# Mamba's prologue: ScalarE weighs the second expert's rows of ten groups, VectorE adds them in one operation a group, and the loads get seven places

## The chip, the cores and the metric

The kernel runs on one core of a Trainium2 chip. The metric is device time in microseconds of one execution; a change is judged by the median of a few executions. Engines are named as in the profile: PE is TensorE, DVE is VectorE, ACT is ScalarE, POOL is GpSimd, SP is SyncE, whose queue issues most of the DMA.

## What is computed

A "macaron" block over 32 sequences of 256 tokens with 128 features each: half a mixture of experts, two Mamba passes (forward and on the flipped sequence), half a mixture of experts again. Every token goes to its two best of eight experts. The part that this change touches is the end of the first mixture of experts, where each token's residual takes up its two experts' outputs.

```python
x = x + 0.5 * moe(layernorm(x))          # top 2 of 8 experts, weights by softmax over the two
x = x + mamba1(layernorm(x)) + mamba2(flip(layernorm(x)))
x = x + 0.5 * moe(layernorm(x))
```

## The kernel before, in words

The 8192 tokens lie in SBUF as `X`, 64 tiles of 128 tokens by 128 features in float32. Four tiles make a group, so there are 16 groups, and group g is also pair g of sequences in the Mamba part. The expert outputs of the first mixture lie in DRAM (`token_outputs`, called `yt` in the code), two rows of 128 features a token; `wt[:, k, tile]` holds the weight of expert k for each token, the factor 0.5 included.

After the last expert output is stored, **the prologue of Mamba** begins. It does three things on five engines, each of which works its own list in order.

1. **Combining.** SP's `load_early(g)` (lines 359 to 361) fetches the 512 KB of group g into one of `Y_BUFS` = 3 places, which lie in `wd_sb` (the down weights, not needed until the second mixture). The load of group g waits until group g - 3 has been combined. DVE's `combine_early(g)` (line 803) waits for the load and calls `combine`: four operations "row of expert 0 times its weight plus X", a wait for their end (`comb_first`), then four such operations for expert 1, the last of which counts up `comb_done`.
2. **Preparing the first unit.** DVE takes statistics of group 0 (`layernorm(0)`), POOL makes the scale and shift from them, ACT normalises (`normalise(0)`), PE transposes, ACT copies (`normT(0)`), PE runs a convolution as 16 matrix products, ACT applies silu (`silus(0, 0)`, two of the convolution and two of the z projection), PE projects, ACT's `split_hi(0, 0)` takes the result out of PSUM with two operations (lines 1121 and 1123), DVE's `split_lo(0, 0)` takes the remainder, PE projects the step size, ACT does abs, exp and ln (`softplus_parts`, `log1pexp`), and DVE's `step_size(0, 0)` finishes `delta`.
3. **Starting the loop over 32 units.** From `delta` POOL makes `du` (line 561), PE transposes it, and the products and scans begin.

The order on DVE is written out by hand in lines 935 to 942: `combine_early(0)`, `layernorm(0)`, groups 1 to `EARLY` - 1 = 9, `split_lo(0, 0)`, groups 10 to 15, `step_size(0, 0)`. The order on ACT is in lines 1232 to 1238: `normalise(0)`, `normT(0)`, `silus(0, 0)`, `split_hi(0, 0)`, `columns_of_B(0)`, `softplus_parts(0, 0)`, `log1pexp(0, 0)`. The last mixture's outputs are combined by the same `combine` at the end of the kernel, from four places `y_in` in the general buffer `buf`.

Of the kernel before, what the change touches and what calls it, by code (L numbers as in the profile page):

```python
# [23 lines left out]
ALU = mybir.AluOpType  # L24
ACT = mybir.ActivationFunctionType
AX_X = mybir.AxisListType.X
P = 128
DMA = 16
# [21 lines left out]
SUM_AT = {6: (0, 1, 2), 7: (3, 4), 9: (5, 6), 11: (7, 8), 12: (9,), 13: (10,), 15: (11,), 16: (12, 13), 18: (14,  # L50
    15)}
SP_AT = {"rows": 8}
EARLY, Y_BUFS = 10, 3


NSTATE = 16
# [67 lines left out]
def macaron_kernel(nc, x, gateT, wgT, wuT, wdT, inT, xpT, dtpT, chan, outT, ident, tri, e_rank,  # L124
# [5 lines left out]
    E = gateT.shape[1]  # L130
    I = wgT.shape[1] // E
    IC = I // P
    DI = inT.shape[2] // 2
    C = DI // P
# [9 lines left out]
    G = 4  # L144
# [16 lines left out]
    with ExitStack() as ctx:  # L161
        def sb(name, shape, dt=F32):
            return ctx.enter_context(nc.sbuf_tensor(name, shape, dt))
# [5 lines left out]
        X = sb("X", [P, NT, D])  # L169
        wgu = sb("wgu", [P, 2 * E * I])  # L170
        wg_sb, wu_sb = wgu[:, 0:E * I], wgu[:, E * I:2 * E * I]
        wd_sb = sb("wd_sb", [P, E * IC, D])
# [29 lines left out]
        wt = sb("wt", [P, 2, NT])  # L202
# [22 lines left out]
        def carve(at, n):  # L225
            return buf[:, at:at + n]
# [32 lines left out]
        ST = carve(13872, NT * 6).rearrange("p (t k) -> p t k", k=6)  # L259
        tc8 = buf[0:1, 14256:14256 + TILES * E].rearrange("p (t e) -> p t e", e=E)  # L260
        assert 14256 + TILES * E <= BUF
        y_pre = wd_sb[:, 0:Y_BUFS * G * 2, :].rearrange("p (b t k) d -> p b t k d", t=G, k=2)
        duT = wd_sb[:, Y_BUFS * G * 2:, :].rearrange("p (q c) d -> p q (c d)", c=C)
        assert E * IC == Y_BUFS * G * 2 + G * C
        y_in = carve(0, 8 * G * D).rearrange("p (b t k d) -> p b t k d", t=G, k=2, d=D)
        SLi = carve(11040, 2 * NT).bitcast(I32)
        SLp = carve(11168, 2 * NT).bitcast(I32)

# [32 lines left out]
        def half_in(n, b):  # L301
# [2 lines left out]

        names = """
            fetch_turn rstd_turn out_turn aggr_turn loaded_x0 loaded_x1 loaded_x2 loaded_x3 loaded_s loaded_m
            loaded_w pad_in y_pre0 y_pre1 y_pre2 y_in0 y_in1 y_in2 y_in3 consts xn_stored0 xn_stored1 xn_stored2 xn_stored3 xn_stored4 xn_stored5 xn_stored6 xn_stored7 iota_done
            hot_pe hot_part is_col hot_pool hot_act ids_ready
            gate_spread shift_all_done xn_act lT_pe lT_act lback_pe stats_done dve_norm act_norm xt_pre rstd_done xn_done moment before_done xt_done xnT_done
            logit_done logits_act route_dve route_pe route_act xin0 xin1 xin2  # L310
# [5 lines left out]
        s = {n: sem(n) for n in names}  # L316
# [3 lines left out]
        def _(sp):  # L320
# [33 lines left out]
            def y_rows(g):  # L354
                return yt[bass.ds(g * (2 * G * P), 2 * G * P), :].rearrange("(t p k) d -> p t k d", p=P, k=2)
# [2 lines left out]

            def load_early(g):
                wait(sp, s["comb_done"], g - Y_BUFS + 1)  # L360
                sp.dma_start(y_pre[:, g % Y_BUFS, :, :, :], y_rows(g)).then_inc(s[f"y_pre{g % Y_BUFS}"], DMA)

            for g in range(NG):
                load_early(g)
# [208 lines left out]
        def _(dve):  # L573
            V = nc.vector
# [214 lines left out]
            def combine(m, g, rows):  # L789

                for k in range(2):
                    for t in range(G):
                        xt = X[:, bass.ds(g * G + t, 1), :].rearrange("p t d -> p (t d)")
                        ins = V.scalar_tensor_tensor(out=xt, in0=rows[:, t, k, :], scalar=wt[:, k, bass.ds(g * G + t, 1)],  # L794
                                                     in1=xt, op0=ALU.mult, op1=ALU.add)
                    ins.then_inc(s["comb_done" if k else "comb_first"], 1)
                    if k == 0:
                        dve.wait_ge(s["comb_first"], m * NG + g + 1)
# [3 lines left out]

            def combine_early(g):
                dve.wait_ge(s[f"y_pre{g % Y_BUFS}"], (g // Y_BUFS + 1) * DMA)
                combine(0, g, y_pre[:, g % Y_BUFS, :, :, :])

            dve.wait_ge(s["loaded_m"], 10 * DMA)
            for r in range(2):
                for c in range(C):
                    ins = V.tensor_tensor(tap_diag[:, r * C + c, :, :],  # L810
                                          id_sb[:, :].unsqueeze(1).broadcast_to([P, KW, P]),
                                          ch[:, r, c, CONV:CONV + KW].unsqueeze(2).broadcast_to([P, KW, P]), ALU.mult)
            ins.then_inc(s["diag_ready"], 1)
            dve.wait_ge(s["taps_spread"], 2 * C)
            for r in range(2):
                for c in range(C):
                    cols = slice(c * P, (c + 1) * P)
                    ins = V.tensor_tensor(tapW[:, r, :, cols], bank[r * C + c].rearrange("p (j d) -> p j d", j=KW),
                                          in_sb[:, r, cols].unsqueeze(1).broadcast_to([P, KW, P]), ALU.mult)
            ins.then_inc(s["taps_ready"], 1)  # L820
            dve.wait_ge(s["taps_ready"], 1)
            for r in range(2):
                for c in range(C):
                    ins = V.tensor_scalar(in_sb[:, r, c * P:(c + 1) * P], id_sb[:, :], ch[:, r, c, DSK:DSK + 1], None,
                                          ALU.mult)
# [134 lines left out]
        def _(act):  # L960
            A = nc.scalar
# [119 lines left out]
            def step(ins):  # L1081
                ins.then_inc(s["act_pre"], 1)

            def normalise(p):

                act.wait_ge(s["shift_pre"], p + 1)
                wait(act, s["xt_pre"], p)
                for t in range(G):
                    ins = A.activation(xn4[:, t, :], X[:, bass.ds(p * G + t, 1), :].rearrange("p t d -> p (t d)"),
                                       ACT.Identity, bias=shift[:, t:t + 1], scale=rs[:, t:t + 1])  # L1090
                ins.then_inc(s["act_norm"], 1)
# [7 lines left out]
            def normT(p):  # L1099

                act.wait_ge(s["xt_pre"], p + 1)
                wait(act, s["pe_pre"], done(PE_PRE, "z1_1", p - 1))
                src = bank[7].rearrange("p (s t) -> p s t", s=S)
                A.activation(xnT[:, 0, :, :], src, ACT.Copy).then_inc(s["act_norm"], 1)
                A.activation(xnT[:, 1, :, ::-1], src, ACT.Copy).then_inc(s["act_norm"], 1)  # L1105

            def silus(p, r):

                for c in range(C):
                    act.wait_ge(s["pe_pre"], done(PE_PRE, f"conv{c}_{r}", p))  # L1110
                    step(A.activation(xc[r][:, c * W:(c + 1) * W], bank[6 + c], ACT.Silu, bias=ch[:, r, c, CB:CB + 1]))
                if not isinstance(p, int) or 2 * p + r >= 2:
                    act.wait_ge(s["gated"], 2 * p + r - 1)
                for c in range(C):
                    act.wait_ge(s["pe_pre"], done(PE_PRE, f"z{c}_{r}", p))
                    step(A.activation(zs[r][:, c * W:(c + 1) * W], bank[6 + c], ACT.Silu))
                A.preload_act_table_set("natural_log_exp_and_others")

            def split_hi(p, r):
                act.wait_ge(s["pe_pre"], done(PE_PRE, f"xdbl{r}", p))  # L1120
                step(A.activation(BCs[r][:, :], bank[6][0:ROWS, :], ACT.Identity, bias=id_sb[0:ROWS, BC + RK:BC + RK + 1]))
                wait(act, s["bc_stored"], (p * 2 + r) * DMA)
                A.activation(bc_out[:, :], bank[6][0:BC, :], ACT.Copy).then_inc(s["bc_copied"], 1)
# [39 lines left out]
            def columns_of_B(u):  # L1163

                act.wait_ge(s["BT_pe"], u + 1)
                A.activation(BT[:, u % 2, :, :], bank[7][:, 0:G * NS].rearrange("p (q n) -> p q n", n=NS),
                             ACT.Copy).then_inc(s["BT_done"], 1)
# [49 lines left out]
            def pair(p, first, last):  # L1217
                for r in range(2):
                    pv, rv = (p, 1) if r == 0 else (p + 1, 0)
                    prep = not (last and r == 1)  # L1220
                    for n in range(NS):
# [7 lines left out]
                            decay(pv, rv, n + DECAY_LEAD - NS)  # L1229
                        beside(p, r, n + 0.5, first, last)  # L1230

            normalise(0)
            normT(0)
            silus(0, 0)
            split_hi(0, 0)
            columns_of_B(0)
            softplus_parts(0, 0)
            log1pexp(0, 0)
# [455 lines left out]
```

## Time and profile before

| | |
|---|---|
| median of 3 runs | 2641.31 us (2636.72, 2641.31, 2641.5) |
| the profiled execution, its own time | 2638.63 us |
| span of the profiled execution, first to last instruction | 2636.8 us |
| busy share of the span: PE, DVE, ACT, POOL | 85%, 85%, 72%, 83% |
| mean granted clock of PE | 0.961 |
| Mamba's prologue, from DVE's first combining to `step_size` | 503.52 to 541.88 us |

The profiled execution's own time is 1.83 us more than its span. The prologue is some 38 us of 2637. Times in rows are microseconds from the span's start; two durations of one engine can overlap, since the next instruction starts before the one ahead of it has written its last element.

### The profile page before, as it was taken

The page shows a single profiled execution, that of the slowest core. Times are in us where ns is not written, and L with a number is a line of the kernel's source. Part 1 is how long each engine was busy: PE and PEld are TensorE (multiplying, and loading weights), DVE is VectorE, ACT ScalarE, POOL GpSimd, SP SyncE. Part 2 cuts the span into 40 slices and gives each one's busy share as a digit, 9 for nine tenths or more (in the row PEclk, how much of TensorE's full clock was granted, in tenths as well). Part 3 has the DMA queues.
Part 4 walks back from the last instruction along what each step waited for, and adds up shares of the span by engine and source line. Part 5 has one row for each costly group of instructions (what it writes and reads, how often), then busy time and mean ns, then how long its engine had stood idle before and what let it go on. Part 6 is the DMA issues. An engine that isn't in the chain of part 4 may idle for free.

```text
span 2636.8 us, 49017 instructions
## 1 busy us (share of the span) xinstructions
PE 2236.8 (85%) x15840; PEld 1912.6 (73%) x15840; DVE 2253.8 (85%) x3430; ACT 1910.5 (72%) x3628; POOL 2198.8 (83%) x1402
## 2 busy tenths in 40 slices
PE   4899999769889888898898888988988668999992
PEld 2799999547677676776776766766767647999992
DVE  8766666789999999999999999999999897666666
ACT  3355555478999998999999999999999544555551
POOL 3577777359999999999999999999999936777771
PEclk8899999879999999999999999999999888999996
DMA  7011111433333333333333333333333240111126
GB/s 247 15 49 50 49 49 50 114 110 108 100 109 102 105 109 106 109 102 105 105 108 101 112 101 105 110 107 106 105 103 108 79 160 25 49 50 49 49 49 205
DMA packets 155261, 248.60 MB, mean 94 GB/s; under 512 B 22066, under 2 KB 63954, under 8 KB 154322
## 3 DMA queue, kind: packets, MB, share of 16 engines
q1 hardware_dynamic: 136450, 202.92, 25.4%
q0 software_dynamic: 18208, 37.26, 5.2%
q10 hardware_dynamic: 432, 6.29, 0.6%
q8 instruction: 88, 1.44, 0.2%
q14 instruction: 83, 0.68, 0.1%
HBM read 213.10 MB, written 33.29 MB: 93 GB/s over the span
## 4 chain that ended last, share of the span: by engine, by line
POOL 26%; PE 24%; issue 20%; DVE 16%; ACT 9%; DMA 4%; POOLq 0%; SPq 0%; ACTq 0%; DVEq 0%
POOL buf L481 10%; POOL buf L542 8%; DVE buf L907 7%; PE bank L1533 6%; POOL token_outputs L491 5%; PE bank L1408 4%; PE bank L1508 3%; PE bank L1318 3%; ACT over L1150 3%; DVE X L794 3%; ACT scaled L1183 2%; DMA buf<-state_rows 2%; DVE buf L894 2%; POOL buf L529 2%; DVE bank L879 2%
## 5 line engine op out<-in xcount | busy, mean ns | idle before, releaser
L542 POOL TENSOR_TENSOR buf<-buf 128x1024 f32<-128x1024 f32 x512 | 1200.0, 2377 | 32.8 <-PE bank L1533 27.6
L907 DVE TENSOR_TENSOR_SCAN buf<-over,bank 128x512 f32<-128x512 f32 x832 | 953.0, 1197 | 4.6 <-PE bank L1508 2.5
L1150 ACT ACTIVATE over<-wgu,negA 128x510 f32<-128x510 f32 x832 | 541.5, 710 | 40.4 <-DVE buf L907 28.9
L1533 PE MATMUL bank<-id_sb,buf 128*128 128x128 f32 x4096 | 517.1, 280 | 6.2 <-POOL buf L542 6.2
L1533 PEld LDWEIGHTS bank<-id_sb,buf 128*128 128x128 f32 x4096 | 479.7, 145 | 56.3 <-issue 46.5
L1337 PE MATMUL bank<-parts 128*128 128x256 f32 x3408 | 480.2, 291 | 3.0 <-issue 1.5
L1337 PEld LDWEIGHTS bank<-parts 128*128 128x128 f32 x3408 | 428.7, 192 | 6.7 <-issue 3.7
L1183 ACT ACTIVATE scaled<-wd_sb,I 128x256 f32<-128x256 f32 x896 | 377.2, 497 | 22.4 <-PE bank L1508 22.3
L491 POOL DMA_INDIRECT token_outputs<-buf,slot_out x284 | 287.1, 1011 | 110.3 <-issue 83.5
L481 POOL DMA_INDIRECT buf<-token_rows,slot_token x284 | 297.8, 1049 | 95.4 <-issue 89.5
L1508 PE MATMUL bank<-id_sb,scaled 128*128 128x128 f32 x1792 | 256.2, 280 | 89.0 <-ACT scaled L1183 38.2
L1508 PEld LDWEIGHTS bank<-id_sb,scaled 128*128 128x128 f32 x1792 | 203.0, 142 | 167.3 <-issue 68.9
L766 DVE TENSOR_TENSOR buf<-buf,bank 128x512 f32<-128x512 f32 x284 | 192.7, 679 | 115.7 <-ACT buf L1045 103.4
L1358 PE MATMUL bank<-buf 128*128 128x128 f32 x2272 | 276.4, 275 | 1.7 <-DVE buf L766 1.7
L1358 PEld LDWEIGHTS bank<-buf 128*128 128x128 f32 x2272 | 265.6, 192 | 2.1 <-DVE buf L766 2.1
L754 DVE TENSOR_TENSOR parts<-wgu,parts 128x512 fp32r<-128x512 f32 x284 | 183.8, 689 | 79.2 <-ACT parts L1038 79.1
L879 DVE TENSOR_TENSOR bank<-wgu,bank 128x512 f32<-128x512 f32 x384 | 243.4, 678 | 9.4 <-PE bank L1475 7.0
L1408 PE MATMUL bank<-buf 128*128 128x512 f32 (+3 forms) x512 | 247.3, 598 | 1.2 <-ACT buf L1105 1.2
L894 DVE TENSOR_TENSOR_SCAN buf<-bank,buf 128x256 f32<-128x256 f32 x384 | 231.4, 664 | 9.3 <-issue 8.9
L529 POOL TENSOR_TENSOR buf<-wgu,buf 128x1024 f32<-128x1024 f32 x96 | 228.8, 2383 | 0.0
L1045 ACT ACTIVATE buf<-bank 128x512 f32<-128x512 f32 x284 | 168.1, 592 | 46.4 <-PE bank L1337 45.7
L1051 ACT ACTIVATE buf<-bank 128x256 f32<-128x256 f32 x142 | 54.6, 385 | 189.3 <-PE bank L1358 189.3
(169 smaller groups left out, 2972.3 us busy)
## 6 DMA issues: line engine op xcount, KB each, us to landing
buf<-state_rows SPq DMA_DIRECT2D x608, 256.0 KB, 3.2
token_rows<-buf SPq DMA_DIRECT2D x32, 256.0 KB, 2.3
wd_sb<-token_outputs SPq DMA_DIRECT2D x16, 512.0 KB, 4.0
buf<-token_outputs SPq DMA_DIRECT2D x16, 512.0 KB, 5.0
buf<-token_rows,slot_token POOLq DMA_INDIRECT x284, 2.6
token_outputs<-buf,slot_out POOLq DMA_INDIRECT x284, 2.3
out<-X SPq DMA_DIRECT2D x16, 256.0 KB, 3.6
wgu<-wgT ACTq DMA_DIRECT2D x1, 2048.0 KB, 7.9
```

The costliest lines, as they stand in the source:

```text
L481: pool.indirect_dma_start(out=xin[:, i % 4, h, :], out_offset=None, in_=xn_rows[:, :], in_offset=bass.IndirectOffsetOnAxis(ap=slot_token[: ...
L491: pool.indirect_dma_start(out=yt[:, :], out_offset=bass.IndirectOffsetOnAxis(ap=slot_out[:, i * HT + h:i * HT + h + 1], axis=0), in_=yo[:, ...
L542: pool.tensor_tensor(hC[:, b, :].rearrange("p (c w) -> p c w", c=C), hs[:, b, :].rearrange("p (c w) -> p c w", c=C), Cs[:, b, :].unsqueeze ...
L879: V.tensor_tensor(bank[c], du[r][:, c * W:(c + 1) * W], B_bank[vector_before(0, n) % 2], ALU.mult).then_inc(s["mul_done"], 1)
L907: V.tensor_tensor_scan(hs[:, b, w], dA[:, b, c, :, :].rearrange("p s t -> p (s t)"), source, 0.0, ALU.mult, ALU.add).then_inc(s[f"scan_don ...
L1150: ins = A.activation(dA[:, n % R, c, :, 1:], delta[r][:, c * W:(c + 1) * W].rearrange("p (s t) -> p s t", s=S)[:, :, 1:], ACT.Exp, scale=n ...
L1183: ins = A.activation(scaled[:, turned_before(u, n) % 2, q, :], duT[:, q, :], ACT.Copy, scale=BT[:, u % 2, q, n:n + 1])
L1337: ins = M.matmul(bk[:, c * TP:(c + 1) * TP], w[:, b, cols], xx[:, b, :], start=(j == 0), stop=(j == 2))
L1358: ins = M.matmul(bank[7][:, h * D:(h + 1) * D], hid[:, b, c * TP + h * P:c * TP + (h + 1) * P], wd_e[:, q, c * D:(c + 1) * D], start=(c == ...
L1408: ins = M.matmul(acc[:, :, j:], tapW[:, r, KW - 1 - j, c * P:(c + 1) * P], xnT[:, r, :, 0:L - j], start=(j == 0), stop=(j == KW - 1), skip ...
L1508: ins = M.transpose(turned_bank(n, c)[:, q * P:(q + 1) * P], scaled[:, turned_before(u, n) % 2, q, c * P:(c + 1) * P], id_sb[:, :])
L1533: ins = M.matmul(bank[4 + q // 2][:, at:at + P], hC[:, n % R, c * W + q * P:c * W + (q + 1) * P], id_sb[:, :], is_transpose=True, start=Fa ...
```

## The change

The constants become `EARLY` = 13, `WEIGHED` = 10, `Y_PRE` = 3 and `Y_BUFS` = 7. The first three of the seven places stay in `wd_sb`, the other four are the places `y_in`. For groups 0 to 9 DVE does expert 0 as before, waits for that and for ACT's `early_weighed`, and then adds the second expert's rows of all four tiles in one operation of 512 columns. ACT multiplies those rows by their weights in place (`weigh_early`), four operations of 128 columns a group, in pieces between the steps of its list. Groups 10 to 15 are combined as before. On DVE `split_lo(0, 0)` stands behind group 12 instead of group 9.

```diff
-EARLY, Y_BUFS = 10, 3
+EARLY, WEIGHED, Y_PRE, Y_BUFS = 13, 10, 3, 7
...
+        def early_rows(g):
+            b = g % Y_BUFS
+            return y_pre[:, b, :, :, :] if b < Y_PRE else y_in[:, b - Y_PRE, :, :, :]
...
             def load_early(g):
                 wait(sp, s["comb_done"], g - Y_BUFS + 1)
-                sp.dma_start(y_pre[:, g % Y_BUFS, :, :, :], y_rows(g)).then_inc(s[f"y_pre{g % Y_BUFS}"], DMA)
+                sp.dma_start(early_rows(g), y_rows(g)).then_inc(s[f"y_pre{g % Y_BUFS}"], DMA)
...
             def combine_early(g):
                 dve.wait_ge(s[f"y_pre{g % Y_BUFS}"], (g // Y_BUFS + 1) * DMA)
-                combine(0, g, y_pre[:, g % Y_BUFS, :, :, :])
+                if g >= WEIGHED:
+                    combine(0, g, early_rows(g))
+                    return
+                for t in range(G):
+                    at = g * G + t
+                    ins = V.scalar_tensor_tensor(out=X[:, at, :], in0=early_rows(g)[:, t, 0, :], scalar=wt[:, 0, at:at + 1],
+                                                 in1=X[:, at, :], op0=ALU.mult, op1=ALU.add)
+                ins.then_inc(s["comb_first"], 1)
+                dve.wait_ge(s["comb_first"], g + 1)
+                dve.wait_ge(s["early_weighed"], g + 1)
+                tiles = slice(g * G, (g + 1) * G)
+                V.tensor_tensor(X[:, tiles, :], X[:, tiles, :], early_rows(g)[:, :, 1, :],
+                                ALU.add).then_inc(s["comb_done"], 1)
...
+            def weigh_early(g):
+                act.wait_ge(s[f"y_pre{g % Y_BUFS}"], (g // Y_BUFS + 1) * DMA)
+                for t in range(G):
+                    at = g * G + t
+                    ins = A.activation(early_rows(g)[:, t, 1, :], early_rows(g)[:, t, 1, :], ACT.Copy,
+                                       scale=wt[:, 1, at:at + 1])
+                ins.then_inc(s["early_weighed"], 1)
...
+            for g in range(3):
+                weigh_early(g)
             normalise(0)
+            weigh_early(3)
             normT(0)
+            for g in range(4, 8):
+                weigh_early(g)
             silus(0, 0)
             split_hi(0, 0)
+            for g in range(8, WEIGHED):
+                weigh_early(g)
             columns_of_B(0)
```

Two places show what now stands in a row. The first is DVE's list around group 9 of the prologue; before, group 9 (its rows in place 0), then `split_lo` (the row into `BCs`), then the first rows of group 10:

```order
L794 SCALAR_TENSOR_TENSOR X<-wd_sb,wt,X 128x128 [waits y_pre0]
L794 SCALAR_TENSOR_TENSOR X<-wd_sb,wt,X 128x128 x3
L794 SCALAR_TENSOR_TENSOR X<-wd_sb,wt,X 128x128 [waits comb_first]
L794 SCALAR_TENSOR_TENSOR X<-wd_sb,wt,X 128x128 x3
L854 TENSOR_TENSOR BCs<-bank_7,BCs 40x512 [waits act_pre]
L794 SCALAR_TENSOR_TENSOR X<-wd_sb,wt,X 128x128 [waits y_pre1]
```

In the change the same list reads, for groups 8 and 9 (places 1 and 2) and the start of group 10:

```order
L815 SCALAR_TENSOR_TENSOR X<-wd_sb,wt,X 128x128 [waits y_pre1]
L815 SCALAR_TENSOR_TENSOR X<-wd_sb,wt,X 128x128 x3
L821 TENSOR_TENSOR X<-X,wd_sb 128x512 [waits early_weighed,comb_first]
L815 SCALAR_TENSOR_TENSOR X<-wd_sb,wt,X 128x128 [waits y_pre2]
L815 SCALAR_TENSOR_TENSOR X<-wd_sb,wt,X 128x128 x3
L821 TENSOR_TENSOR X<-X,wd_sb 128x512 [waits early_weighed,comb_first]
L799 SCALAR_TENSOR_TENSOR X<-buf,wt,X 128x128 [waits y_pre3]
```

The second half of a group became one row that also waits for ACT, and the row into `BCs` is no longer here but behind group 12.

The second place is ACT's list from the convolution's silu to the columns of B (the row into `I`, made by `columns_of_B`). Before:

```order
L1111 ACT_TABLE_LOAD
L1111 ACTIVATE wgu<-bank_7,ch 128x512 [waits pe_pre] x2
L1116 ACTIVATE wgu<-bank_7 128x512 [waits pe_pre] x2
L1117 ACT_TABLE_LOAD
L1121 ACTIVATE BCs<-bank_7,id_sb 104x512 [waits pe_pre]
L1123 ACTIVATE bc_out<-bank_7 32x512
L1166 ACTIVATE I<-bank_7 128x64 [waits BT_pe]
```

In the change, from the weighing of group 7 (place 0) on; the two pairs of rows behind `bc_out` are groups 8 and 9:

```order
L1105 ACTIVATE wd_sb<-wd_sb,wt 128x128 [waits y_pre0]
L1105 ACTIVATE wd_sb<-wd_sb,wt 128x128 x3
L1136 ACT_TABLE_LOAD
L1136 ACTIVATE wgu<-bank_7,ch 128x512 [waits pe_pre] x2
L1141 ACTIVATE wgu<-bank_7 128x512 [waits pe_pre] x2
L1142 ACT_TABLE_LOAD
L1146 ACTIVATE BCs<-bank_7,id_sb 104x512 [waits pe_pre]
L1148 ACTIVATE bc_out<-bank_7 32x512
L1105 ACTIVATE wd_sb<-wd_sb,wt 128x128 [waits y_pre1]
L1105 ACTIVATE wd_sb<-wd_sb,wt 128x128 x3
L1105 ACTIVATE wd_sb<-wd_sb,wt 128x128 [waits y_pre2]
L1191 ACTIVATE I<-bank_7 128x64 [waits BT_pe]
```

The weighing of groups 8 and 9 stands behind `split_hi`, and so behind all rows that wait for PE's convolution and projections (`pe_pre`).

## Rows read from the trace of the kernel before

**Rows 1.** The page's first line.

```profile
span 2636.8 us, 49017 instructions
```

**Rows 2.** Timeline of DVE, 499 to 546 us: start, duration, line, output<-inputs, count, idle before.

```profile
503.52 2.31 DVE L794 SCALAR_TENSOR_TENSOR X<-wd_sb,wt,X 128x128 f32<-128x128 f32 x8
505.98 0.87 DVE L843 BATCH_NORM_STATS2 st<-X 128x6 f32<-128x128 f32 x4
...
507.30 20.08 DVE L794 SCALAR_TENSOR_TENSOR X<-wd_sb,wt,X 128x128 f32<-128x128 f32 x72
527.41 0.69 DVE L854 TENSOR_TENSOR BCs<-bank,BCs 40x512 fp32r<-40x512 f32 x1
528.14 11.21 DVE L794 SCALAR_TENSOR_TENSOR X<-wd_sb,wt,X 128x128 f32<-128x128 f32 x40
539.53 2.31 DVE L794 SCALAR_TENSOR_TENSOR X<-wd_sb,wt,X 128x128 f32<-128x128 f32 x8 [0.18 <-DMA wd_sb<-token_outputs]
541.88 1.22 DVE L860 SCALAR_TENSOR_TENSOR wgu<-bank,over 128x1024 f32<-128x1024 f32 x1
```

**Rows 3.** The chain that ended last, 503 to 549 us: start, duration, what.

```profile
503.52 1.15 DVE X L794 x4
504.69 1.15 DVE X L794 x4
...
543.18 2.36 POOL wgu L561
```

**Rows 4.** Timeline of ACT, 505 to 570 us.

```profile
509.76 1.65 ACT L1089 ACTIVATE xn<-X,shift,rs 128x128 f32<-128x128 f32 x4 [13.09 <-POOL shift L516]
...
513.78 1.28 ACT L1111 ACT_TABLE_LOAD   x1
519.34 0.69 ACT L1111 ACTIVATE wgu<-bank,ch 128x512 f32<-128x512 f32 x1 [4.27 <-PE bank L1408]
522.75 0.69 ACT L1111 ACTIVATE wgu<-bank,ch 128x512 f32<-128x512 f32 x1 [2.73 <-PE bank L1408]
...
527.15 0.57 ACT L1123 ACTIVATE bc_out<-bank 32x512 f32<-32x512 f32 x1
...
531.56 1.06 ACT L1136 ACTIVATE over<-over 128x1024 f32<-128x1024 f32 x1
```

**Rows 5.** Timeline of PE, 480 to 570 us.

```profile
513.82 8.89 PE L1408 MATMUL bank<-buf 128*128 128x512 f32 x16 [1.18 <-ACT buf L1105]
...
528.62 0.47 PE L1451 MATMUL bank<-BCs,dtp_high 104*128 104x512 f32 x1 [0.41 <-ACT I L1166]
...
548.36 6.06 PE L1408 MATMUL bank<-buf 128*128 128x512 f32 x10
```

**Rows 6.** ACT's products with a weight for each partition, groups by line and form, 0 to 503 us.

```profile
L1019 ACT ACTIVATE buf<-buf,dest_sb 128x142 f32<-128x142 f32 x32 | 11.5, 406 | 37.8 <-DVE buf L717 34.9 <-PE bank L1318 2.9
```

**Rows 7.** The same operations in ACT's timeline, two in a row.

```profile
100.66 0.72 ACT L1019 ACTIVATE buf<-buf,dest_sb 128x142 f32<-128x142 f32 x2 [1.66 <-DVE buf L717]
```

**Rows 8.** DVE's timeline, 480 to 486 us: two operations of two SBUF tensors, 512 columns.

```profile
484.11 1.29 DVE L754 TENSOR_TENSOR parts<-wgu,parts 128x512 fp32r<-128x512 f32 x2 [0.72 <-ACT parts L1038]
```

**Rows 9.** The loads of the groups: SP's timeline, and time from issue to landing.

```profile
499.55 35.74 SPq L361 DMA_DIRECT2D wd_sb<-token_outputs  x16
...
DMA to landing us min/median/max: 3.7/4.0/5.8
```

**Rows 10.** Windows: busy times, PE's clock, DMA share, GB/s.

```profile
499.50:503.50 4.00, 0.00 (x0) 0.00 (x0) 3.91 (x12) 0.00 (x0) 0.00 (x0) 1.00 0.68 206
...
502.50:505.00 2.50, 0.00 (x0) 0.00 (x0) 2.39 (x9) 0.00 (x0) 0.00 (x0) 0.77 1.10 366
```

**Rows 11.** Windows of PE alone: length, busy (count), clock, DMA share, GB/s.

```profile
513.80:517.00 3.20, 3.18 (x4) 0.50 0.88 265
...
518.00:530.00 12.00, 10.11 (x34) 1.00 0.77 231
...
545.50:551.00 5.50, 4.64 (x12) 0.50 0.07 20
```

More of the change, by code:

```diff
@@ L261, in macaron_kernel @@
         assert 14256 + TILES * E <= BUF
-        y_pre = wd_sb[:, 0:Y_BUFS * G * 2, :].rearrange("p (b t k) d -> p b t k d", t=G, k=2)
-        duT = wd_sb[:, Y_BUFS * G * 2:, :].rearrange("p (q c) d -> p q (c d)", c=C)
-        assert E * IC == Y_BUFS * G * 2 + G * C
+        y_pre = wd_sb[:, 0:Y_PRE * G * 2, :].rearrange("p (b t k) d -> p b t k d", t=G, k=2)
+        duT = wd_sb[:, Y_PRE * G * 2:, :].rearrange("p (q c) d -> p q (c d)", c=C)
+        assert E * IC == Y_PRE * G * 2 + G * C
         y_in = carve(0, 8 * G * D).rearrange("p (b t k d) -> p b t k d", t=G, k=2, d=D)
+        def early_rows(g):
+            b = g % Y_BUFS
+            return y_pre[:, b, :, :, :] if b < Y_PRE else y_in[:, b - Y_PRE, :, :, :]
         SLi = carve(11040, 2 * NT).bitcast(I32)
@@ L306, in macaron_kernel @@
             fetch_turn rstd_turn out_turn aggr_turn loaded_x0 loaded_x1 loaded_x2 loaded_x3 loaded_s loaded_m
-            loaded_w pad_in y_pre0 y_pre1 y_pre2 y_in0 y_in1 y_in2 y_in3 consts xn_stored0 xn_stored1 xn_stored2 xn_stored3 xn_stored4 xn_stored5 xn_stored6 xn_stored7 iota_done
+            loaded_w pad_in y_pre0 y_pre1 y_pre2 y_pre3 y_pre4 y_pre5 y_pre6 early_weighed y_in0 y_in1 y_in2 y_in3 consts xn_stored0 xn_stored1 xn_stored2 xn_stored3 xn_stored4 xn_stored5 xn_stored6 xn_stored7 iota_done
             hot_pe hot_part is_col hot_pool hot_act ids_ready
```

## The prediction

> **What bounds the kernel now.** I read the page first [rows 1], then DVE's timeline over the stage that the diff touches [rows 2]: from 503.52 to 541.88 us DVE does hardly anything but combine. Groups 1 to 9 take 507.30 to 527.41, so 2.23 us a group of eight operations, and the only load it waits for costs 0.18 us ahead of the last group. The chain of work that ended last runs through the same operations [rows 3], and behind them through `step_size` and POOL's product; the units' loop starts from there. So DVE's list sets when the loop starts, and a microsecond there is a microsecond of the kernel. I then read ACT [rows 4] and PE [rows 5] beside it, since the change makes DVE wait for ACT. ACT is idle until POOL's shift arrives at 509.76, and later waits mostly for PE: its first silu starts at 519.34, the second at 522.75, and `split_hi` ends at 527.15 + 0.57 = 527.72. That time is set by the chain normalise, transposes, convolution (513.82 and 8.89 us long), projections, not by ACT's own load.
>
> **What the change adds and removes, by rows.**
>
> DVE, per group: four operations with the wait behind them take 504.69 - 503.52 = 1.17 us [rows 3]. They stay. The other four become one operation of 512 columns from two SBUF tensors. Two of that kind take 1.29 us [rows 8]; with 0.69 us for the last (the duration of the 512-column row of `split_lo` [rows 2]) one costs 0.60 us. Where DVE's next row waits, as behind `split_lo` (528.14 - 527.41), it is 0.73. I take 0.62. A group then costs 1.79 instead of 2.23, and ten groups would save 4.4 us (3.3 with 0.73).
>
> ACT, per group: four products of 128 columns with a weight for each partition. The same operation on 142 columns takes 406 ns alone [rows 6] and two take 0.72 [rows 7], so they follow each other at 0.31. Four take 3 x 0.31 + 0.40, about 1.31 us. Four normalising operations of 128 columns, which also have a bias, take 1.65 [rows 4]; that is my upper end.
>
> A page weighed against this: the Trainium skill, "VectorE: DVE Perf Modes", section "The TRN2 errata", says that SBUF operations pay a fixed cost each, and puts a ScalarE operation at 224 cycles plus its columns at 1.2 GHz. For 128 columns that is an estimate of 0.29 us, 1.17 us for four, where the rows give 1.31; by the page's price the sum below would be 0.14 us smaller.
>
> Loads: with seven places the first seven groups are issued at once. In before, three issued from 499.55 on let group 0 land by 503.52, when 4.0 x 206 GB/s = 824 KB had moved [rows 9, 10]. A third of that is 275 KB, less than group 0's 524 KB, so the loads are served nearly one after the other and group 0 should land as early as now. At 366 GB/s [rows 10] a group takes 1.43 us, less than 1.79, so later groups are there in time.
>
> **The walk through the prologue.** Group 0: ACT weighs it from about 503.5 to 504.8, DVE adds at 504.9, and the statistics start at about 505.63 instead of 505.98 [rows 2]. Everything that hangs on them (normalise, convolution, `split_hi`) comes 0.35 earlier. ACT weighs groups 1 and 2 while it is idle anyway. DVE goes on with group 1 at 506.95. At group 3 it waits 0.7 us, since ACT weighs it only behind normalise (511.06 + 1.31 = 512.37), and at group 4 another 0.6, since that stands behind `normT` (513.43 + 1.31 = 514.74). Groups 5, 6 and 7 find their rows weighed (516.05, 517.36, 518.67). ACT then has the table load of 1.28 us and the first silu, done at 520.64; PE's convolution lets the second silu start only at 522.4, so nothing on that chain gets later.
>
> Now **the stall that decides**. DVE has done expert 0 of group 8 at 521.95. The row behind it waits for the weighing of group 8, which in ACT's list stands behind both pairs of silu and behind `split_hi`. That ends at 527.72 - 0.35 = 527.37, the weighing at 528.68, and DVE adds at 528.73. It has stood still for 6.8 us, more than all it can have saved. Queued behind that row on DVE are groups 9 to 15, `split_lo` and `step_size`; nobody can pass.
>
> From there the sum is short, because all before it is absorbed by the stall:
>
> - group 8's addition 0.62: 529.35
> - group 9: 1.79 (its rows are weighed at 529.99, in time): 531.14
> - groups 10 to 12 as before, 3 x 2.23: 537.84
> - `split_lo` 0.73: 538.57
> - groups 13 to 15, 6.70: `step_size` at 545.27, against 541.88 now.
>
> That is **3.4 us later**. Cross-check: waits 0.7 + 0.6 + 6.8 = 8.1, less 4.4 saved, 0.18 of the load's wait and some 0.1 of rounding.
>
> `split_lo` itself now runs at 537.84 instead of 527.41. What hangs on it is the step size: PE starts at 528.62 [rows 5] and ACT's ln ends at 531.56 + 1.06 = 532.62 [rows 4], 4.5 us behind `split_lo`'s end at 528.10. At a low PE clock I add 0.5. So ln would end at about 538.6 + 5 = 543.6, under the cover of groups 13 to 15, which last until 545.27. I cost it at nothing; 1.6 us of cover are left, and what is beyond them would be paid in full.
>
> PE's clock: the convolution starts at 0.50 (the 1.2 GHz level) and is at 1.00 from 518 on [rows 11]. Ten such products near the restart, most of them at 0.50, take 6.06 us [rows 5, 11], so 0.6 each; 16 would take 9.7, 0.8 more than now. At 0.6 some 5.3 of the 16 are done by 517.0, and the other 10.7 go at (522.71 - 517.0) / 10.7 = 0.53, a mixture; 0.5 each for all would save 0.9. This moves `split_hi` and so the sum by -0.9 to +0.8. In the same way the ten products after the restart might find a higher clock, since PE now works at 539 to 542 and not only until 530: at 0.5 each 1.0 us less. I take no change for both. Weighing at 1.65 a group would delay `normT` by 0.4 and group 8 by 0.3, additions of 0.73 add 0.2. With all ends the sum is between +1.4 and +5.1 us.
>
> Other moved work: SP's `store_rows` comes some 4 us earlier, since the last loads no longer wait for places, and the rows that it feeds are needed only in the loop; no gain. SP and POOL get no new operation, and DVE's instructions get 30 fewer, ACT's 40 more.
>
> **Rivals.**
>
> *The gain lands (faster).* The Trainium skill, "Perfetto Trace Analysis", section "Optimizing Scalar/DVE Operations", says that a saturated DVE may hand work to ScalarE and that grouping into larger operations pays. As a mechanism here: no stall, 4.4 + 0.18 us less, 2638.63 - 4.6 = 2634.0. It needs group 8 weighed by 521.95, 6.8 us before the list allows; for that PE's convolution would have to end about at 516. Against it stands that it ends at 522.71 [rows 5]. Chance 0.05. Even then it is 0.17%, hardly told from no change.
>
> *Seven loads share the DMA engines (slower).* If they are served side by side, group 0 lands when most of 7 x 524 KB = 3.67 MB have moved: at 366 GB/s 10 us behind the first bytes, about 511 instead of 503.5. Weighing, statistics and all that hangs on them are then 7.5 us later, `step_size` 11 us: 2649.6. It is slower by more than 0.2% from a landing at about 505.4 on. The Trainium skill, "DMA: Bandwidth & Descriptors", section "Queues, rings and completion order", says that each DMA engine takes descriptors in ring order; by that, and the 824 KB above agree, the first load isn't held up. Chance 0.08.
>
> *The step size loses its cover (a little slower).* If the chain behind `split_lo` takes 8 us at the low clock instead of 5, `step_size` waits 1.4 more: 2643.4. Chance 0.07.
>
> *Nothing is seen.* The loop has waits of its own, and if one of them in the first units takes up the 3.4 us the time stays at 2638.63. Against it: DVE goes straight from `step_size` into the chain [rows 2, 3]. Chance 0.08.
>
> **How the numbers follow.** The forecast as worked out keeps 0.72. Against the profiled execution's own time it gives 2638.63 + 3.4 = 2642.0. That execution lies 2.7 below the median of the three timed runs (2641.31) and within their spread. I set the level midway, at 2640.0, and predict **2643.4 us**. About 0.2%, 5.3 us, is what a measurement of this kernel can tell from no change. The likeliest case alone, with +1.4 to +5.1 and half the runs' spread of 4.8 around it, reaches from 2639 to 2647.5. The range for 8 in 10 takes in part of the slow rival and a level as low as the fastest run: 2637.5 to 2649. Slower by over 0.2% is the slow rival (0.08) and the upper part of the others, mostly by the runs' scatter (0.12): 0.20. Faster is at most 0.05, the rival that gains. The same: 0.75.
>
> **What would show it.** In the profile after: one wait of DVE for ACT of about 7 us ahead of the 512-column addition of group 8, at 522 to 529, and two short ones at groups 3 and 4; statistics of group 0 near 505.6; ACT's fours at 1.3 us; `split_hi` ending at 527.4; `step_size` near 545.3, with ln done some 1.6 us before. I am wrong if the additions of groups 8 and 9 don't wait, if group 0 lands after 504, or if the second silu starts later than 522.8.

## The result: slower by 0.24%, and the profile after

| | before | after |
|---|---|---|
| median of 20 runs each | 2638.61 us (2635.88 to 2642.29) | 2645.38 us (2641.35 to 2647.12) |
| ratio after to before, with its 95% interval | | 1.0024 (1.0017 to 1.0031), so +6.3 us |
| profiled execution: own time, span | 2638.63, 2636.8 | 2644.76, 2642.9 |
| DVE's MEMSET just ahead of the first combining, to `step_size` | 38.46 us | 43.01 us |

The medians themselves differ by 6.8 us; in what follows a difference of times is worked out from the ratio. The forecast was 2643.4 us with +3.4 us in the prologue. The time fell into the range, the stall came where it was foretold, and the loss is larger: 4.5 us in the prologue and some 2 us more in the time.

DVE's timeline of the kernel after, 495 to 560 us (it answers to [rows 2]; start, duration, line, output<-inputs, count, idle before):

```profile
502.98 1.14 DVE L815 SCALAR_TENSOR_TENSOR X<-wd_sb,wt,X 128x128 f32<-128x128 f32 x4
504.34 0.69 DVE L821 TENSOR_TENSOR X<-X,wd_sb 128x512 f32<-128x512 f32 x1 [0.22 <-ACT wd_sb L1105]
505.18 0.87 DVE L860 BATCH_NORM_STATS2 st<-X 128x6 f32<-128x128 f32 x4
...
511.87 0.69 DVE L821 TENSOR_TENSOR X<-X,buf 128x512 f32<-128x512 f32 x1 [0.71 <-ACT buf L1105]
...
514.21 0.69 DVE L821 TENSOR_TENSOR X<-X,buf 128x512 f32<-128x512 f32 x1 [0.60 <-ACT buf L1105]
...
518.37 1.13 DVE L815 SCALAR_TENSOR_TENSOR X<-wd_sb,wt,X 128x128 f32<-128x128 f32 x4
519.53 0.69 DVE L821 TENSOR_TENSOR X<-X,wd_sb 128x512 f32<-128x512 f32 x1
520.14 1.13 DVE L815 SCALAR_TENSOR_TENSOR X<-wd_sb,wt,X 128x128 f32<-128x128 f32 x4
529.17 0.69 DVE L821 TENSOR_TENSOR X<-X,wd_sb 128x512 f32<-128x512 f32 x1 [7.89 <-ACT wd_sb L1105]
...
531.55 6.76 DVE L799 SCALAR_TENSOR_TENSOR X<-buf,wt,X 128x128 f32<-128x128 f32 x24
538.34 0.69 DVE L871 TENSOR_TENSOR BCs<-bank,BCs 40x512 fp32r<-40x512 f32 x1
...
545.86 1.22 DVE L877 SCALAR_TENSOR_TENSOR wgu<-bank,over 128x1024 f32<-128x1024 f32 x1
```

The three waits are those of groups 3, 4 and 8 (0.71, 0.60 and 7.89 us), and a group without a wait takes 520.14 - 518.37 = 1.77 us. What held group 8 stands in ACT's timeline of the kernel after (it answers to [rows 4]):

```profile
502.96 1.28 ACT L1105 ACTIVATE wd_sb<-wd_sb,wt 128x128 f32<-128x128 f32 x4 [6.85 <-DMA wd_sb<-token_outputs]
...
519.51 0.69 ACT L1136 ACTIVATE wgu<-bank,ch 128x512 f32<-128x512 f32 x1 [0.60 <-PE bank L1440]
522.92 0.69 ACT L1136 ACTIVATE wgu<-bank,ch 128x512 f32<-128x512 f32 x1 [2.73 <-PE bank L1440]
...
527.33 0.57 ACT L1148 ACTIVATE bc_out<-bank 32x512 f32<-32x512 f32 x1
527.80 2.43 ACT L1105 ACTIVATE wd_sb<-wd_sb,wt 128x128 f32<-128x128 f32 x8
...
542.92 1.06 ACT L1161 ACTIVATE over<-over 128x1024 f32<-128x1024 f32 x1
```

The weighing of groups 8 and 9 begins at 527.80, directly behind `split_hi`. Ahead of it ACT is idle for 3.96 of the 10.17 us from 517.63 on: 2.73 us of that is one wait for PE's convolution, with work in its list that needs nothing from PE. The last row above is ln, done at 543.98, 1.9 us ahead of `step_size`.

The convolution is the term that I had wrong. It starts earlier than before (513.00 against 513.82 in [rows 5]) and takes 9.88 instead of 8.89 us, so the second silu starts later (522.92 against 522.75). PE's timeline of the kernel after:

```profile
513.00 9.88 PE L1440 MATMUL bank<-buf 128*128 128x512 f32 x16 [1.17 <-ACT buf L1130]
```

and windows of PE alone in the kernel after (window, length, busy (count), granted clock, DMA share, GB/s):

```profile
516.00:517.00 1.00, 1.00 (x2) 0.50 1.10 347
517.00:518.00 1.00, 1.00 (x2) 0.50 1.11 353
518.00:519.00 1.00, 1.00 (x3) 0.68 1.07 338
```

against the same windows of the kernel before:

```profile
517.00:518.00 1.00, 1.00 (x3) 0.76 0.64 191
518.00:519.00 1.00, 1.00 (x4) 1.00 0.79 268
```

PE's clock stays at 0.50 (1.2 GHz) until past 518 us, while before it had risen by then. PE is fully busy in these windows in both. Over the convolution as a whole, before and then after:

```profile
513.82:522.71 8.89, 8.89 (x17) 0.79 0.80 234
513.00:522.88 9.88, 9.88 (x17) 0.71 1.04 325
```

The length times the granted clock (0.79 and 0.71) is the same in both, 7.0 us: 3.66 us of the convolution were granted at 1.2 GHz before, and 5.65 after. In all fourteen profiled executions of this document the length is 7.06 us, within 0.01, plus half of the time granted at 1.2 GHz in it. The DMA share is higher as well, since more loads run ahead, but among the fourteen it does not go with the length: `places` below, with the same seven places and a share of 0.98, has the shortest convolution of all, 8.55 us.

The rest of the profiled pair: own times differ by 2644.76 - 2638.63 = 6.13 us. The prologue gives +4.55, its earlier start -0.57, the loop 0.00 (1547.48 us from its first to its last scan in both). Of the other 2.15, 1.95 lie in POOL's stretch of gathers and stores in the last mixture (391.03 us against 389.08 from the first to the last), which the change does not touch. In a second profiled pair, of the same two programs, that stretch is 0.70 us shorter after, and the loop 5.19 longer. So what lies outside the prologue is not the same from one execution to the next.

### The profile page after: what moved, and what is told of

Same layout as the page of the kernel before. It is cut to its first block, busy times and chain, and to the rows that moved or that the text cites. A ratio compares the mean times of both kernels' runs of the same rounds, so it can differ in the third digit from the quotient of the medians.

```text
span 2642.9 us, 49037 instructions
## 1 busy us (share of the span) xinstructions
PE 2239.8 (85%) x15840; PEld 1911.9 (72%) x15840; DVE 2249.9 (85%) x3400; ACT 1922.2 (73%) x3668; POOL 2200.2 (83%) x1402
## 4 chain that ended last, share of the span: by engine, by line
POOL 28%; issue 22%; PE 21%; DVE 15%; ACT 8%; DMA 5%; POOLq 0%; SPq 0%; ACTq 0%; DVEq 0%
POOL buf L486 10%; POOL buf L547 10%; DVE buf L924 6%; PE bank L1565 5%; POOL token_outputs L496 5%; PE bank L1440 4%; DMA buf<-state_rows 3%; PE bank L1350 3%; PE bank L1540 3%; POOL buf L534 2%; ACT over L1175 2%; DVE buf L911 2%; ACT scaled L1208 2%; DVE bank L896 2%; PE bank L1369 2%
```

## The experiments

**Theory.** The loss is DVE's stall at group 8: its weighing stands behind `split_hi` in ACT's list. Put ahead of the silus, the wait goes and the shorter groups show. **Rivals** for the loss: the seven loads (L), the later `split_lo` (S), ACT's forty more operations ahead of the unit (A). A fourth question (D): does a later start of the loop cost more than the delay itself?

"Stage" is the time from that MEMSET to `step_size` in one profiled execution, "ln" the end of ACT's ln in it. Its differences are against 38.46 us. Times are medians, ratios with 95% intervals against the kernel before of the same batch (medians 2639.33 in batch 1, 2637.58 in 2, 2638.77 in 3). The last column has the two differences from before in us: the stage's, and the time's as worked out from the ratio.

| kernel, batch | convolution | `split_lo` starts | ln | stage | median us (runs) | ratio, interval | stage, time vs before |
|---|---|---|---|---|---|---|---|
| before | 8.89 | 24.00 | 29.21 | 38.46 | | | |
| after | 9.88 | 35.49 | 41.12 | 43.01 | 2645.38 (20) | 1.0024 (1.0017, 1.0031) | +4.5, +6.3 |
| `ahead`, 1 | 8.74 | 27.61 | 33.24 | 35.13 | 2637.72 (11) | 0.9996 (0.9987, 1.0005) | -3.3, -1.1 |
| `lo10`, 1 | 10.01 | 28.88 | 34.52 | 43.08 | 2646.67 (7) | 1.0028 (1.0017, 1.0039) | +4.6, +7.4 |
| `eight`, 1 | 8.75 | 28.50 | 34.13 | 36.02 | 2639.13 (11) | 0.9995 (0.9986, 1.0004) | -2.4, -1.3 |
| `places`, 1 | 8.55 | 24.04 | 28.90 | 38.24 | 2638.14 (11) | 0.9996 (0.9987, 1.0005) | -0.2, -1.1 |
| `best`, 2 | 9.05 | 25.35 | 30.93 | 33.75 | 2632.01 (11) | 0.9981 (0.9972, 0.9990) | -4.7, -5.0 |
| `spare`, 2 | 9.04 | 24.03 | 29.32 | 38.22 | 2638.15 (11) | 1.0001 (0.9992, 1.0010) | -0.2, +0.3 |
| `before_again`, 2 | 9.64 | 24.66 | 30.85 | 38.94 | 2636.36 (11) | 0.9998 (0.9989, 1.0007) | +0.5, -0.5 |
| `after_again`, 2 | 9.03 | 34.63 | 40.27 | 42.15 | 2641.65 (11) | 1.0022 (1.0013, 1.0031) | +3.7, +5.8 |
| `stall_only`, 3 | 9.92 | 30.16 | 35.79 | 44.36 | 2646.16 (10) | 1.0026 (1.0016, 1.0035) | +5.9, +6.9 |
| `late`, 3 | 10.03 | 25.50 | 31.49 | 43.88 | 2645.58 (11) | 1.0023 (1.0014, 1.0032) | +5.4, +6.1 |
| `three`, 3 | 9.05 | 29.85 | 41.36 | 41.39 | 2645.49 (10) | 1.0025 (1.0015, 1.0035) | +2.9, +6.6 |
| `ahead_again`, 3 | 10.12 | 27.56 | 33.19 | 35.08 | 2639.63 (12) | 0.9999 (0.9991, 1.0008) | -3.4, -0.3 |

**`ahead`: groups 8 and 9 are weighed with 4 to 7, ahead of the silus.**

```diff
-            for g in range(4, 8):
+            for g in range(4, WEIGHED):
                 weigh_early(g)
             silus(0, 0)
             split_hi(0, 0)
-            for g in range(8, WEIGHED):
-                weigh_early(g)
```

> The change, but ACT weighs groups 8 and 9 ahead of the two silu pairs, right behind group 7, and nothing behind split_hi. Theory (the stall at group 8 behind split_hi is the whole loss): weighing ends at about 520 us, the table load and the first silu at about 522.2, still under the convolution's end, so the silus come no later; DVE has no wait at groups 8 and 9, and from the first combining to step_size it takes 35 to 36 us against 38.4 before and 42.9 in the change. Time 2635 to 2637, ratio to before 0.9985 to 0.9995. Rival one (seven loads at once, or ACT's products, slow the chain down): the ratio stays at 1.001 or more. Rival two (split_lo behind group 12 makes the step size late): DVE waits ahead of step_size and the stage stays over 38 us.

DVE's timeline of `ahead`, groups 7, 8 and 9 and `step_size`:

```profile
519.52 0.69 DVE L821 TENSOR_TENSOR X<-X,wd_sb 128x512 f32<-128x512 f32 x1
521.30 0.69 DVE L821 TENSOR_TENSOR X<-X,wd_sb 128x512 f32<-128x512 f32 x1
523.07 0.69 DVE L821 TENSOR_TENSOR X<-X,wd_sb 128x512 f32<-128x512 f32 x1
...
537.99 1.22 DVE L877 SCALAR_TENSOR_TENSOR wgu<-bank,over 128x1024 f32<-128x1024 f32 x1
```

The wait of 7.89 us is gone, and DVE is where it was up to there (519.52 against 519.53). `step_size` comes 7.87 us earlier than after. So the place of two groups in ACT's list carries the whole loss. The stage is 3.3 us shorter than before, but the time is the same as before, above the range that was expected; see "left open" below.

**`lo10`: `split_lo` back behind group 9** (`EARLY` = 10), for rival S.

> The change with EARLY = 10, so that split_lo stands behind group 9 again. Theory (stall): group 8 still waits 7 to 8 us, the step size is under cover either way, and from the first combining to step_size it takes 42.9 us again; time 2644 to 2646, ratio 1.002 to 1.003. Rival (late split_lo costs, by its own cover or by what PE does late at 539 to 542): the ratio falls to 1.001 or less.

DVE's timeline of `lo10`:

```profile
529.49 0.69 DVE L821 TENSOR_TENSOR X<-X,wd_sb 128x512 f32<-128x512 f32 x1 [8.02 <-ACT wd_sb L1105]
...
531.99 0.69 DVE L871 TENSOR_TENSOR BCs<-bank,BCs 40x512 fp32r<-40x512 f32 x1
...
546.18 1.22 DVE L877 SCALAR_TENSOR_TENSOR wgu<-bank,over 128x1024 f32<-128x1024 f32 x1
```

`split_lo` is 6.6 us earlier in the stage, ln is done 8.6 us ahead of `step_size` instead of 1.9, and the stage and the time are as after. S falls: there was cover enough in the change.

**`eight`: no group weighed behind `split_hi`, groups 8 and 9 as before** (`WEIGHED` = 8).

> The change with WEIGHED = 8: groups 8 and 9 are combined by DVE alone, so ACT weighs nothing behind split_hi. Theory (stall): no wait at group 8, 0.9 us more than with all ten ahead of the silus: 36 to 37 us from the first combining to step_size, time 2636 to 2638, ratio 0.999 to 0.9998. Rival (loads or ACT's other products are the cost): ratio 1.001 or more, as in the change.

No wait at groups 8 and 9 (the two short ones at groups 3 and 4 stay), and a stage 0.89 us longer than that of `ahead`: two groups at 2.23 instead of 1.77 make 0.92. A weighed group is worth 0.46 us to DVE.

**`places`: the kernel before with the seven places alone**, for rival L.

```diff
-EARLY, Y_BUFS = 10, 3
+EARLY, WEIGHED, Y_PRE, Y_BUFS = 10, 0, 3, 7
```

(against the kernel before; with `early_rows` and the loads into it, as in the change, and no weighing)

> The kernel before with seven places for the loads alone: no weighing on ACT, EARLY = 10. Theory (stall): only the wait of 0.18 us for the last loads goes; stage 38.2 us, time 2638 to 2639, ratio 0.9995 to 1.0005. Rival (seven loads at once share the DMA engines): group 0 lands after 504, the stage is longer, ratio 1.001 or more.

Stage and time are those of before, and the load of group 0 lands 3.92 us after its issue, against 3.87 before and 3.90 after. L falls.

**`spare`: `places`, and ACT does forty products that nobody reads**, of 102 columns instead of 128, where `ahead` weighs groups 0 to 9, all ahead of the silus. For rival A.

```diff
+                    ins = A.activation(carve(4096 + 102 * at, 102), id_sb[:, 0:102], ACT.Copy,
+                                       scale=wt[:, 1, at:at + 1])
```

> The kernel before with seven places, and ACT does 40 products more at the places where the first ten groups are weighed (all ahead of the silus), but on other data, 102 columns each, into a region that nobody reads: no row of a group is weighed and DVE combines as before. Theory (only the order of weighing matters): as with the seven places alone, stage 38.2 us, ratio 0.999 to 1.0005. Rival (40 operations more on ACT cost some 2 us elsewhere, by the program's length or otherwise): the same stage, but ratio 1.0002 to 1.0015, 1 to 3 us more than the seven places alone.

Stage and time are those of `places` and of before: ACT's additional work as such costs the prologue nothing, and A falls as the cause of the stage's loss. The interval of the time (-2.1 to +2.6 us) leaves room for up to 2.6 us elsewhere.

**`best`: `ahead`, and groups 13 to 15 weighed too**, behind `split_hi`, where ACT has time and DVE comes for them only 4 us or more later; `split_lo` behind group 11. The edit is against the kernel after:

```diff
-EARLY, WEIGHED, Y_PRE, Y_BUFS = 13, 10, 3, 7
+EARLY, WEIGHED, Y_PRE, Y_BUFS = 12, 10, 3, 7
...
-                if g >= WEIGHED:
+                if WEIGHED <= g < 13:
...
-                dve.wait_ge(s["early_weighed"], g + 1)
+                dve.wait_ge(s["early_weighed"], g + 1 if g < WEIGHED else g - 2)
...
-            for g in range(4, 8):
+            for g in range(4, WEIGHED):
                 weigh_early(g)
             silus(0, 0)
             split_hi(0, 0)
-            for g in range(8, WEIGHED):
-                weigh_early(g)
+            weigh_early(13)
             columns_of_B(0)
+            for g in range(14, NG):
+                weigh_early(g)
```

> All ten early groups weighed ahead of the silus, and groups 13 to 15 weighed too, behind split_hi (group 13, then the columns of B, then 14 and 15); split_lo behind group 11. Theory (a group costs 1.78 us instead of 2.23 as long as its rows are weighed before DVE comes to it): from the first combining to step_size 33.7 to 34.5 us, with no long wait, against 35.1 with ten ahead and 38.5 before. Time 4 us less than before, 2634 to 2636, ratio 0.998 to 0.999. Rival (weighing on ACT costs about 2 us elsewhere in the kernel, as the medians of the first runs hint): the stage is as short, but the ratio is 0.9985 to 0.9995. Rival (the columns of B or the step size come late): DVE waits ahead of step_size.

DVE's timeline of `best`, the last group and `step_size`:

```profile
534.30 0.69 DVE L821 TENSOR_TENSOR X<-X,wd_sb 128x512 f32<-128x512 f32 x1
535.02 1.23 DVE L877 SCALAR_TENSOR_TENSOR wgu<-bank,over 128x1024 f32<-128x1024 f32 x1
```

ACT's timeline of `best`, its ln:

```profile
531.15 1.06 ACT L1161 ACTIVATE over<-over 128x1024 f32<-128x1024 f32 x1
```

The stage falls to 33.75 us, ln is still done 2.8 us ahead of `step_size`, and the time is 0.19% under before (0.9981, interval wholly under 1). So it beats before, and with it the kernel after, which ran at 1.0022 in the same batch (`after_again`).

**`three`: `best` with three places** (`Y_BUFS` = 3).

> The version with groups 0 to 9 and 13 to 15 weighed, but with three places for the loads as before. Theory: a load waits until the group three before is combined and lands 4 us later, so a group takes about 2 us instead of 1.78, ACT's weighing ahead of the silus waits for loads and the silus come some 4 us later; stage 36.5 to 39.5 us instead of 33.75, ratio 0.9995 to 1.0008. Rival (the places don't matter, three are enough): stage below 34.5 us, ratio about 0.998.

Rows of ACT's and DVE's timelines of `three`:

```profile
540.01 1.28 ACT L1105 ACTIVATE wd_sb<-wd_sb,wt 128x128 f32<-128x128 f32 x4 [3.56 <-DMA wd_sb<-token_outputs]
...
544.46 1.23 DVE L877 SCALAR_TENSOR_TENSOR wgu<-bank,over 128x1024 f32<-128x1024 f32 x1 [2.38 <-ACT over L1161]
```

With three places ACT stands 3.56 us before the load of group 15, and ln, which is behind that in its list, is late: `step_size` waits 2.38 us. The expectation had no such wait and missed: it gave 36.5 to 39.5 us and a ratio of 1.0008 at most, and the stage is 41.39 and the ratio 1.0025. The seven places do nothing by themselves (`places`), and this order of weighing needs more than three.

**`stall_only`: `places`, and DVE waits ahead of group 8 until `split_hi` is done.** No weighing at all.

```diff
+                    if g == 8:
+                        dve.wait_ge(s["bc_copied"], 1)
                     combine(0, g, early_rows(g))
```

> The kernel before with seven places, no weighing, and one wait put in: DVE holds group 8 until ACT's split_hi has ended (its count bc_copied), as the change holds it 1.3 us longer. Theory (a stall behind split_hi is what costs): group 8 goes on at about 24.5 us from the first combining, the stage is 42 to 43 us, and the time is 3.5 to 4.5 us more than before, ratio 1.0013 to 1.0018. Rival A (a prologue that ends late brings some 2 us more elsewhere, whoever makes it late): ratio 1.002 to 1.0025. Rival B (weighing, not the wait, brings the 2 us): ratio as in the theory.

DVE's timeline of `stall_only`, group 8:

```profile
528.92 4.54 DVE L799 SCALAR_TENSOR_TENSOR X<-wd_sb,wt,X 128x128 f32<-128x128 f32 x16 [5.91 <-ACT bc_out L1150]
```

The idle time of 5.91 us is found again in full in the stage (+5.9) and in the time (+6.9, interval 4.2 to 9.2). Both are above what was expected (42 to 43 us, 1.0013 to 1.0018); the convolution took 9.92 us here, 1.03 more than before, and that lengthens the wait. The stall alone makes a loss of the size of the change's.

**`late`: `places`, and sixteen operations that nobody reads on DVE ahead of `step_size`**, for question D.

```diff
+            for k in range(16):
+                V.scalar_tensor_tensor(out=carve(4096 + P * k, P), in0=id_sb[:, :], scalar=wt[:, 0, k:k + 1],
+                                       in1=ones_sb[:, :], op0=ALU.mult, op1=ALU.add)
             step_size(0, 0)
```

> The kernel before with seven places and 16 more operations of DVE on spare data right ahead of step_size, so that the loop starts 4.4 us later with nothing else changed. Theory: stage 42.6 us, time 4.2 to 4.5 us more than before, ratio 1.0016 to 1.0018. Rival A (a late start of the loop brings some 2 us more): ratio 1.002 to 1.0026.

DVE's timeline of `late`:

```profile
528.22 0.69 DVE L871 TENSOR_TENSOR BCs<-bank,BCs 40x512 fp32r<-40x512 f32 x1 [1.53 <-ACT BCs L1149]
...
542.30 4.29 DVE L960 SCALAR_TENSOR_TENSOR buf<-id_sb,wt,ones_sb 128x128 f32<-128x128 f32 x16
```

The added row is 4.29 us; a long convolution (10.03) makes `split_lo` wait another 1.53 us for `split_hi`. Together they make the stage 5.6 us longer than that of `places` and 5.4 longer than before, and the time 6.1 (interval 3.7 to 8.4). A late start costs about its delay. The ratio lies in the range of the rival, 1.002 to 1.0026, but that was written for a delay of 4.4 us. D has no support, and up to 3 us more than the delay are not excluded.

**`before_again`, `after_again`, `ahead_again`: the same programs once more.**

> The kernel before once more, as a control: ratio 1.000 within 0.0008, stage 38.4 us. How far the rest of the kernel differs between two executions of the same program, and so whether 2 us outside the prologue mean anything, is read from its trace.

> The change once more, as a control: stage 42.5 to 43.5 us, ratio 1.0015 to 1.003. Theory (the stage is the whole loss): the rest of the kernel is as long as in the control of before, within 2 us either way, and the medians differ by 4.5 us. Rival (2 us elsewhere): the medians differ by 6 to 7 us again.

> The version with all ten groups weighed ahead of the silus once more, since its first median (1.1 us less than before, interval 3.4 less to 1.3 more) lay above what its stage gives (3.3 less). Theory: stage 35.1 us, ratio 0.9982 to 0.9992. Rival (it costs 2 us elsewhere): ratio 0.9994 to 0.9998.

The first two repeat the result (0.9998 and 1.0022). The third repeats that the 3.3 us of `ahead` do not come through: 0.9999, above the 0.9982 to 0.9992 that its theory gave. The intervals leave that order a gain of at most 0.13% (3.4 us) in one batch and 0.09% (2.4 us) in the other.

**Left open.** Stage and time agree for `places`, `spare`, `late`, `best` and, within 1.1 us, `stall_only` and `eight`. For after, `lo10`, `three` and `ahead`, and again in the repeats of after and `ahead`, the time is 1.8 to 3.7 us above what the stage says, with half widths of the intervals of 1.8 to 2.9 us, and all to one side. A part can be the stage's own scatter, since it is that of one execution (43.01 and 42.15 us for two of the kernel after). For `ahead` the profile shows where its gain went: from the start of the loop's last scan to the end of the span, a stretch that is mostly the last mixture, it takes 546.4 and 546.2 us in its two profiled executions, against 542.6 and 545.0 in the two of before. The first pair's 3.8 us are more than the 3.3 that the stage gained. Over all fourteen this stretch goes from 542.6 to 546.4 us, with a mean of 543.7 in the six executions without weighing and 545.1 in the eight with it; the two groups overlap, so this is a hint and no cause. The loop's length scatters by more than 2 us as well (below), so that a single profile cannot settle it. All of these four kernels weigh groups on ACT, but so does `best`, which is not above. This part, about 2 of the 6.3 us, has no cause that is shown.

## Why the prediction was right, and where it was not

- **The stall.** Right in place and mechanism. DVE's wait was 7.89 us instead of 6.8. DVE arrived 0.67 earlier than forecast (521.28 instead of 521.95), because the prologue began 0.54 earlier in this execution and groups took 1.77 instead of 1.79; that is absorbed by the wait. `ahead` shows that it is the cause, `stall_only` that it suffices.
- **The mis-sized term: `split_hi` 0.35 us earlier.** I took no change of PE's clock and gave the range -0.9 to +0.8. The convolution took 0.99 more, above that end, because 5.65 instead of 3.66 us of it were granted at 1.2 GHz, so that in the stage `split_hi` ended at 25.05 instead of 24.31, where I had 23.96. These 1.1 us are the difference between +4.5 measured in the stage and +3.4. I had also named "second silu later than 522.8" as what would make me wrong: it started at 522.92. A second execution of the changed kernel had a convolution of 9.03 us and a stage of 42.15, +3.7. The forecast's value was nearly right for that one; the mistake was a range too narrow at its long end. The fourteen profiled convolutions lie from -0.34 to +1.23 us around the 8.89 that I started from. In the kernel before only the long end of the same scatter is on the path: there `split_lo` waits for the first operation of `split_hi`, which ended some 0.15 us ahead of it in that profile. In `before_again`, with a convolution of 9.64 us, DVE's timeline has

```profile
525.57 0.69 DVE L854 TENSOR_TENSOR BCs<-bank,BCs 40x512 fp32r<-40x512 f32 x1 [0.43 <-ACT BCs L1121]
```

and the stage is 0.48 longer. In the changed kernel, where DVE is 7 us early, a shorter convolution shortens the stage too, and all of the scatter is on the path. I also took no change for the ten products behind the restart: they took 6.36 instead of 6.06 us, and nothing came of it, since the first scan starts 4.89 us behind `step_size` in both kernels.
- **Prices.** ACT's four products took 1.28 us (1.31 forecast), DVE's wide addition and what follows 0.61 (0.62), the short waits 0.71 and 0.60 (0.7 and 0.6). For eight products in a row, 2.43 us with 388 ns for a single one, the distance is (2.43 - 0.39) / 7 = 0.29 us. The last of a row takes its full 0.39, so four come to 3 x 0.29 + 0.39 = 1.26. The Trainium skill, "VectorE: DVE Perf Modes", section "The TRN2 errata", prices one such operation at 224 cycles plus its columns, 0.29 us as an estimate; the trace agrees with it as a distance between operations, not as the duration of one.
- **The cover of the step size.** Right: ln was done 1.9 us ahead of `step_size` (1.6 forecast).
- **The loads.** Right: group 0's rows were there at 502.96, and `places` shows no cost. In the profile after, the first seven loads land 1.5 us apart (1.43 forecast), so they are served one after the other.
- **The gain that was a rival.** It needed group 8 weighed ahead of DVE's arrival, and with that order it does appear in the stage (`ahead` -3.3), and with three more groups in the time (`best` -5.0). The Trainium skill, "Perfetto Trace Analysis", section "Optimizing Scalar/DVE Operations", says that a saturated DVE may hand work to ScalarE. The runs agree where each group is weighed before DVE comes to it, 0.9981 in `best`, and not where two groups are weighed behind ACT's waits, 1.0024 in the change.
- **The level.** I set 2640.0 for the kernel before, and it ran at 2638.61, 1.4 lower. The medians' difference is 6.8 us, 3.4 more than the sum. So the forecast time is off by 2.0 only because the two errors partly cancel, which is luck. The +4.5 us of the stage lies within the sum's +1.4 to +5.1; the +6.3 of the time does not, and the part beyond the stage has no term in the prediction. The bound of 0.2% was just passed (interval 0.17 to 0.31%), so the case that I had given 0.20 came in, not the one with 0.75.

## What to carry to other kernels

When work is handed to a helper engine, look at what stands ahead of it in the helper's list and not at how idle the helper is: ACT was idle for 2.73 us in one place, and the eight products that DVE needed were queued behind that wait. Place the helper's part by when the receiver arrives (in `best` DVE came to group 8 at 519 us, and to group 13 only at 530): what is wanted early goes ahead of the helper's late waits, and what is wanted late may stand behind them. And a new wait on a chain with scatter puts all of that scatter onto the path, where before only its long end was felt.

## What the runs showed of the hardware that I had not expected

The same program does not meet the same PE clock each time. The prologue's convolution, 16 products with an unchanged stretch of PE work ahead, took 8.55 to 10.12 us in fourteen profiled executions; the time granted at 1.2 GHz within it went from 2.96 us in the shortest (`places`) to 6.11 in the longest (`ahead_again`), and each us of that made it half a us longer. In the loop, whose work is the same in all kernels, the time from the first to the last scan went from 1543.49 (`ahead_again`) to 1551.34 us (`after_again`); `ahead`, the same program as `ahead_again`, had 1547.51. Windows of PE alone over the loop, of `ahead`:

```profile
560.00:2040.00 1480.00, 1296.67 (x8645) 0.98 0.35 105
```

of `ahead_again`:

```profile
560.00:2040.00 1480.00, 1292.14 (x8686) 0.99 0.36 106
```

The one with the shorter loop has the higher mean clock, by a hundredth. Added up over the clock records of the loop, the 1.2 GHz level was granted for 37.7 us in `ahead_again` (1543.49 us) and 40.3 in `best` (1544.03), the two shortest loops, and for 83.1 us in the longest, `after_again`. Between these ends it tells little: `ahead` had 69.0 us of it, and the ten other loops had 46.9 to 63.6 us and took 1545.6 to 1548.7 us in no such order. So the clock as the cause of the loop's scatter is not shown. That scatter, 7.9 us over the fourteen executions and 4.0 between two of one program, is of the size of this whole change: only many runs tell such changes apart.
